# Expert-output gathers: adding inside the transfer, or copying into a ring of tiles that GpSimd adds

## The edit

The gathers that added no longer do. Each copies its 128x128 tile into one of eight slots of `xs_a`; after the wait that lets transfer n go (n-3 has landed), GpSimd adds tile n-3 to `x`. New waits hold a slot until its tile was added and keep the adds of one tile of `x` in order. VectorE and the output store wait for the adds in place of the landings. The copying gathers of layer 1 take the three buffers in a rotated order, and the one that uses `xs_a` waits for the last add.

```diff
+RING = 8
+SUMMED = tuple((0, b) for b in range(B)) + tuple((1, b) for b in range(B) if (1, b) not in PLAIN)
...
         def gather_buffer(layer, b):
-            return b % 3 if layer else 0
+            return (b + 1) % 3 if layer else 0
...
+        def summed_count(layer, b):
+            return TT * TOPK * (SUMMED.index((layer, b)) + 1)
...
                 if (1, b) not in PLAIN:                       # SyncE, store of the output
-                    for lane in landed:
-                        sp.wait_ge(lane, landed_count("gather", 1, b))
+                    sp.wait_ge(summed, summed_count(1, b))
...
                 else:                                         # VectorE, combined_stats
-                    for lane in landed:
-                        dve.wait_ge(lane, landed_count("gather", 0, b))
+                    dve.wait_ge(summed, summed_count(0, b))
...
-            transfers, rests = count(), count(1)
+            transfers, rests, sums, ringed = count(), count(1), count(), count()
+            unsummed = deque()
...
             def next_lane():
                 n = next(transfers)
                 if n >= FLIGHT:
                     pool.wait_ge(landed[(n - FLIGHT) % LANES], 16 * ((n - FLIGHT) // LANES + 1))
+                    if unsummed and unsummed[0][0] == n - FLIGHT:
+                        add_rows(*unsummed.popleft()[1:])
                 return landed[n % LANES]
+
+            def add_rows(tile, slot):
+                n = next(sums)
+                if n >= TT:
+                    pool.wait_ge(summed, n - TT + 1)
+                g.tensor_tensor(x[:, tile, :], x[:, tile, :], xs_a[:, slot, :], ALU.add).then_inc(summed, 1)
...
                 if not adding and last_reader(layer, b):
                     pool.wait_ge(added, last_reader(layer, b))
+                if not adding and gather_buffer(layer, b) == 0:
+                    pool.wait_ge(summed, summed_count(*SUMMED[-1]))
                 for c in range(TOPK):
                     for t in range(TT):
+                        number = TT * TOPK * transfer_order().index(("gather", layer, b)) + TT * c + t
                         lane = next_lane()
...
                         if adding:
-                            g.indirect_dma_start(x[:, TT * b + t, :], None, rows, index, compute_op=ALU.add).then_inc(lane, 16)
+                            j = next(ringed)
+                            if j >= RING:
+                                pool.wait_ge(summed, j - RING + 1)
+                            g.indirect_dma_start(xs_a[:, j % RING, :], None, rows, index).then_inc(lane, 16)
+                            unsummed.append((number, TT * b + t, j % RING))
```

More of the change, by code:

```diff
@@ L381, in build @@
         added = sem("added")
+        summed = sem("summed")
         ln2 = sem("ln2")
```

## The computation

```python
x = x + attn_a(layernorm(x))      # 16 heads, causal, rope
x = x + ffn(layernorm(x))         # layer 0 below
x = x + attn_b(layernorm(x))      # one head, band mask of width 64
x = x + ffn(layernorm(x))         # layer 1 below

def ffn(x):                       # N = 4096 tokens, 64 experts of 128 x 128
    sel = sigmoid(x @ expert_sel.T)
    sel_val, sel_idx = top_k(sel, 4)
    gates[token, sel_idx] = sel_val
    h = einsum('nd,kde->nke', x, keys)
    return einsum('nke,kev->nv', relu(h) * gates[:, :, None], values)
```

## Where the time went without the edit

| what | value |
|---|---|
| median of 3 runs | 1250.84 us (1242.46 to 1255.04) |
| the profiled execution: its own time | 1252.76 us |
| its span in the profile | 1244.7 us |
| granted clock of TensorE, mean | 0.821 |
| GpSimd busy | 858.4 us, 69% of the span |
| TensorE busy | 823.5 us, 66% |
| VectorE busy | 729.3 us, 59% |
| ScalarE busy | 558.8 us, 45% |
| software DMA queue | 36096 packets, 33.59 MB, 13.6% of 16 engines |

### Profiler output for the unedited kernel

One profiled execution on the slowest core, in us unless ns is written; L12 is line 12 of the kernel. 1 busy time (PEld: TensorE's weight loads), 2 busy tenths in 40 slices (PEclk: granted clock), 3 DMA queues, 4 the chain that ended last, 5 costly groups with the idle time before them and its releaser, 6 DMA issues.

```text
span 1244.7 us, 22534 instructions
## 1 busy us (share of the span) xinstructions
PE 823.5 (66%) x7290; PEld 600.4 (48%) x7290; DVE 729.3 (59%) x2057; ACT 558.8 (45%) x1505; POOL 858.4 (69%) x908
## 2 busy tenths in 40 slices
PE   1889988888688867797988645354248774992000
PEld 0444444344344326797887533343138774992000
DVE  3787987888888315663667766364236772661111
ACT  1177666666576634474554333033016552661000
POOL 6245567878767675346888878778735578878776
PEclk9899999898899867898998776566569897997555
DMA  6455554522271333596986222222215565995222
GB/s 186 157 183 207 183 192 164 170 72 95 80 219 59 97 114 90 151 255 175 238 189 139 35 47 39 45 45 36 86 58 148 164 179 146 241 263 124 61 70 63
DMA packets 226258, 163.80 MB, mean 132 GB/s; under 512 B 15968, under 2 KB 213600, under 8 KB 226144
## 3 DMA queue, kind: packets, MB, share of 16 engines
q1 hardware_dynamic: 183968, 110.43, 31.2%
q0 software_dynamic: 36096, 33.59, 13.6%
q10 hardware_dynamic: 6080, 18.35, 4.0%
HBM read 78.94 MB, written 83.36 MB: 130 GB/s over the span
## 4 chain that ended last, share of the span: by engine, by line
PE 32%; POOL 23%; issue 18%; DVE 15%; ACT 4%; DMA 4%; another core or an unknown queue 3%; ACTq 0%; POOLq 0%; DVEq 0%; SPq 0%
POOL sorted_rows L1709 6%; POOL x_res L1726 6%; PE ps L754 5%; PE ps L763 5%; PE ps L655 4%; DMA x_res<-result_rows,dest 3%; PE ps L614 3%; PE ps L743 3%; POOL v_aug L1728 2%; ACT arena L960 2%; POOL arena L1759 2%; DVE row_max L1193 2%; POOL w_attn L1696 2%; POOL x_scaled L1728 1%
## 5 line engine op out<-in xcount | busy, mean ns | idle before, releaser
L1726 POOL DMA_INDIRECT x_res<-result_rows,dest x176 | 273.0, 1551 | 59.3 <-issue 47.7
L960 ACT ACTIVATE arena<-ps 128x512 f32<-128x512 f32 x320 | 182.5, 599 | 85.8 <-PE ps L587 82.0
L1709 POOL DMA_INDIRECT sorted_rows<-x_scaled,dest x128 | 126.7, 990 | 78.9 <-ACT x_scaled L926 43.3
L1709 POOL DMA_INDIRECT sorted_rows<-v_aug,dest x128 | 123.6, 965 | 78.9 <-issue 30.1
L1392 DVE COPY arena<-ps 128x512 f32<-128x512 f32 x128 | 88.2, 689 | 133.1 <-PE ps L743 89.2
L754 PE MATMUL ps<-arena 128*128 128x128 f32 x1024 | 147.3, 290 | 22.4 <-DVE arena L1398 10.7
L614 PE MATMUL ps<-arena 64*128 64x128 bf16 (+3 forms) x576 | 129.9, 305 | 32.0 <-DMA arena<-k_parts 15.2
L1193 DVE TENSOR_REDUCE row_max<-ps 128x1 f32<-128x512 f32 (+1 forms) x192 | 127.1, 683 | 36.2 <-PE ps L634 34.5
L754 PEld LDWEIGHTS ps<-arena 128*128 128x128 f32 x1024 | 134.0, 204 | 27.0 <-issue 13.8
L763 PE MATMUL ps<-arena 128*128 x1024 | 139.8, 281 | 3.0 <-ACT arena L949 3.0
L949 ACT COPY arena<-ps 128x512 f32<-128x512 f32 x128 | 74.8, 584 | 147.6 <-PE ps L763 117.8
(11 more groups left out here) (207 smaller groups left out, 1633.7 us busy)
## 6 DMA issues: line engine op xcount, KB each, us to landing
arena<-sorted_rows SPq DMA_DIRECT2D x128, 256.0 KB
result_rows<-arena SPq DMA_DIRECT2D x128, 256.0 KB
sorted_rows<-arena ACTq DMA_DIRECT2D x16, 1024.0 KB, 4.5
arena<-q_parts SPq DMA_DIRECT2D x16, 512.0 KB, 3.9
arena<-k_parts SPq DMA_DIRECT2D x16, 512.0 KB, 4.9
q_parts<-parts SPq DMA_DIRECT2D x52, 128.0 KB, 2.8
k_parts<-parts SPq DMA_DIRECT2D x38, 128.0 KB, 3.0
x_res<-result_rows,dest POOLq DMA_INDIRECT x176
```

What stands on the lines that cost most here:

```text
L960: nc.scalar.activation(prob[:, grp % 2, pr % 2, PROB_AT[u]:PROB_AT[u] + T], ps[:, v % 2, :], ACT.Exp, scale=SCALE_A).then_inc(exp_done, 1)
L1709: g.indirect_dma_start(sorted_d[b // HALF][:, :], bass.IndirectOffsetOnAxis(dest[:, 16 * b + n:16 * b + n + 1], 0), scaled_rows(layer, b)[ ...
L1726: g.indirect_dma_start(x[:, TT * b + t, :], None, rows, index, compute_op=ALU.add).then_inc(lane, 16)
```

## A guess before measuring

GpSimd's issue of transfers was taken as the limit where the change acts. Gains of 13, 20 and 13 us less 2 us gave 44 us, taken as 42 us: 1208 us, range 1185 to 1240.

## Timing with the edit

New time over old: 1.0091, so slower.

The changed kernel takes 1260.37 us, the median of 14 runs (1255.57 to 1267.0), against 1248.82 us (1239.46 to 1257.1, 14 runs) before: a ratio of 1.0091, 95% interval 1.0062 to 1.0120. It is slower by 0.9%, where 1208 us and 3% faster were forecast. The profiled execution took 1257.32 us, with a span of 1251.0 us and a mean granted clock of 0.820.

What follows compares the result with a forecast made beforehand.

Steps and rivals of the forecast that it cites:

- A gather would cost GpSimd 1.57 us in place of 1.85 us: GpSimd's issue: copy 0.94 us, add 0.43 us and gap 0.16 us make a period of about 1.57 us, 0.28 us less.
- The 48 gathers of layer 1: Near the end of the kernel, 48 changed gathers one behind another save 0.28 us each, 13 us.
- The first 80 gathers: In the middle, these gathers of layer 0 end some 22 us earlier, nearly all of it usable.
- The strongest way to slower: Loaded stretches: three periods must cover a copy's flight, add and gap; period 2.2 us, time about 1275 us; slower overall 0.07.
- Those microseconds, put at 20: Middle: layer 1's first scatter, at 724 us, could start earlier as its positions exist at about 703 us; 20 us gained.
- 13 more from the last 48 gathers of layer 0: The last 48 gathers of layer 0 give 13 us more, and the experts of layer 1 move along with the scatters.
- The doubt that VectorE's and TensorE's own chain might bound the middle: Middle of the kernel: that chain, not GpSimd's issue, is the limit, leaving 15 to 20 us of gain; no own chance given.
- The last three adds of an element: At each element's end these adds wait for the next three transfers, giving 2 us back.

## Afterwards

### Why the prediction was wrong

The cause of the measured outcome: between 700 and 900 us GpSimd issues bursts of scatters, one every 1.26 us, and some 12 to 15 us into such a burst the other engines' instructions begin to come late, in steps of 0.71 us, and their semaphores come late too (a wait ends microseconds after the instruction that it waits for). The change made GpSimd's gathers denser (1.60 us apart in place of 1.85 us). That let these slow stretches last longer, until 20 to 27 us after the last scatter in place of 3 to 11 us, and moved them onto the chain of TensorE, ScalarE and VectorE that the scatters wait for. The waits for late semaphores there rose from 78 to 171 us, the ranks of four elements (what TensorE computes towards the positions of the scatters) came 29 to 47 us late, and the last scatter 17 us. With a pause behind every scatter these waits fell to 0 and the changed kernel from 1260 to 1240 us; with only the 48 gathers that stand between the scatters put back, it took 1230 us. With a short memset behind each of these 48 gathers, which puts them 1.78 us apart and changes nothing else, it took 1245 us. With GpSimd held back for some 15 us before the first burst, so that it starts near its old time, it took 1242 us. So both the density of the gathers and the moment of the bursts count.

The points of the forecast, one by one:

- A gather would cost GpSimd 1.57 us in place of 1.85 us, from a copy of 0.94 us, an add of 0.43 us and gaps. Nearly right: 0.96, 0.48 and together 1.60 us.
- The 48 gathers of layer 1, one behind another near the end, would give 13 us. Right in kind, 11 us in size (80.2 us against 91.6 us); alone they made the kernel 0.8% faster.
- The first 80 gathers would end 22 us sooner. They took 139.2 us against 150.3 us (569.8 to 709.0 and 574.0 to 724.3), 11 us less; the first scatter came 15 us sooner because the gathers also began 4 us sooner. Eight of their adds stood waiting for a transfer to land, 6.5 us in all, and one add waited 3.52 us for nothing that the profile shows. The strongest way to slower, a gather every 2.2 us because the flight of a copy and its add would have to fit into three periods, did not come: over the whole kernel an add waited for a landing 13 times, 9.9 us in all.
- Those microseconds, put at 20, and 13 more from the last 48 gathers of layer 0 would be "usable", since the positions for the first scatter are there at 703 us. This is the step that failed: in place of 33 us sooner, the last scatter came 17 us later. It was true that GpSimd could start (708.95 us, the positions being there at 701.9 us). It was not true that the chain behind would then run as it had: its durations were taken from a trace in which GpSimd issued more slowly and at other moments. The second set of positions came at 759.7 us and not at 731.0 us, and from there GpSimd waited for VectorE and not the other way round: 18.1 us in three waits ahead of the scatters of elements 1 to 3, and 17.7 us ahead of those of element 4.
- The doubt that VectorE's and TensorE's own chain might bound the middle pointed the right way and kept its length fixed, which left "15 to 20 us" of gain. The chain does bound the middle after the change, and it also became longer.
- The last three adds of an element waiting for the next transfers were put at 2 us. No row shows a cost of them: VectorE never waited for an add between 560 and 920 us.

What stays open is what the engines share with a burst of scatters. The granted clock of TensorE (0.53 in 740 to 840 us of the changed kernel, 0.59 before) does not explain it: VectorE stumbles in the same steps, and ScalarE's waits end late with theirs. Nor does it look like the fetch of instructions, whose larger queue moved 4 packets between 700 and 900 us both before and after, or the load of the DMA engines, which have less to do in the slow stretches than where none occur (a mean busy share of 0.14 in 740 to 840 us of the changed kernel, against 0.55 in 560 to 720 us). The Trainium skill, "NOTIFIC — the notification-queue block", section 7.1 "Overflow: three behaviours, one of which stalls the engine", says that the block that writes the engines' records holds its producers back when its internal pipeline is full, and never loses a record inside. That could slow several engines at once; no run here can show or exclude it, as every run was recorded.

### What to carry to other kernels

Before one counts a faster GpSimd as time won, one looks in the trace for stretches in which engines that wait for nothing start an instruction only every 0.7 us, or in which a wait ends long after its releaser did, and asks whether GpSimd's indirect transfers stand in a dense row ahead of them: here the denser row cost more on three other engines than it saved on GpSimd, and a short memset between scatters removed the slow stretches and 1.6% of the changed kernel's time. Where two engines feed each other in turn, the duration of a chain is no constant: a change of when a burst starts is tried part by part (first elements, last elements, last layer), since the parts had opposite signs here, and the gain of the good ones together (ratio 0.9865 with elements 5 to 7 of layer 0 left as they were) was hidden in a kernel at 1.0091.

### What the runs showed of the hardware

- Sixteen scatters of 128 rows of 512 bytes, issued every 1.26 us, made instructions of TensorE and VectorE come every 0.71 us or at 1.4 and 2.1 us, and semaphores for ScalarE come late too, beginning some 12 to 15 us into the burst; issued every 1.77 us, they did not. Copying gathers every 1.60 us did not start this either, but kept it going for 15 to 27 us after the last scatter; with one every 1.78 us it ended after 15 to 18 us, and with adding gathers every 1.85 us after 3 to 13 us. What the engines share with the burst stays open.
- An indirect gather that adds occupies GpSimd for 1.55 us against 0.96 us for one that copies the same rows, and it moves its bytes in more packets. The page's lines on the software queue, before and after:

```profile
q0 software_dynamic: 36096, 33.59, 13.6%
```

```profile
q0 software_dynamic: 16384, 33.59, 9.4%
```

  The bytes are the same; the 176 changed gathers account for 36096 - 16384 = 19712 packets, 112 more for each than the 32 (16384 / 512 transfers) that a copy has. The Trainium skill, "DMA: Bandwidth & Descriptors", section "Anatomy of one DMA — SWDGE (gpsimd) path", calls the generation of descriptors a small and variable part of a transfer and puts most of its fixed 2 us into the write receipt. In this kernel's tail, where gathers stand one behind another, the 0.96 and 1.55 us that GpSimd itself is busy set the pace. The transfer takes longer than 2 us here: the first copying gather ended its issue at 570.82 us, and the add that waited for its landing began at 574.64 us, 3.8 us later. How much of that is the write receipt no row shows.
- GpSimd adds a 128x128 float32 tile in 0.46 us (the median of 176). With an add or a memset ahead of it an indirect transfer starts after 0.16 us and not after the 0.30 us that follow another transfer, so 0.14 us of the add is given back.
